# A rebuilt opening, earlier loads of saved states and a last tile in halves, in a fused language-model layer

### Which function is being tuned?

```python
h = jnp.take(L0_tok_W.T, x, axis=0)                # x: 16 x 512 token ids, DIM = 256
# attention slot: a gated input and a linear state space model
n = _layernorm(h)
u = gelu(n @ W_u.T + b_u) * sigmoid(n @ W_g.T + b_g)
uB = u @ Bm                                         # einsum 'btd,hd->tbh', so u @ Bm.T
s = s @ A.T + uB_t                                  # for each of 512 steps, s = 0 at first
y = s @ Cm.T + D
h = h + y
# gated feed-forward with integer weights, SCALE = 1/127, HIDDEN = 768
n = _layernorm(h)
h = h + (silu(n @ wg.T) * (n @ wu.T)) @ wd.T
```

### What was edited?

- **Opening:** the loads are spread otherwise over the two queues, and that of `bm` waits for the last row group of tile 0. TensorE runs five products of zeros first. Seven powers instead of four come ahead of the loop, in between the other work. Each of ScalarE and VectorE has a new order.
- **xT:** tiles 1 and 3 use a second buffer, in `w_ff`, which is not filled yet; up to tile 4 the split of a tile comes at the end of the loop's round before last, instead of at the start of the last.
- **Feed-forward weights:** loaded later and split in six pieces (tiles 3 to 8) instead of three (tiles 2 to 4).
- **GpSimd:** it adds D to a tile two tiles later than before.
- **Phase 2:** SyncE issues the loads of `s_in` ahead of the stores. At the boundary VectorE adds and measures two sets of rows later. The last two products of the last tile are done by halves of its rows, each half added and stored by itself.

```diff
+BV_AHEAD = 4
+FIRST_POWERS = 7
+WARM_UP = 5
+D_LAG = 3
+FIRST_PIECE = 3
...
+        xT_early = w_ff[:, :, 0:KD * COLS].rearrange("p s (k c) -> p s k c", k=KD)
...
+        def x_of(n):
+            return xT_early if n in (1, 3) else xT
...
             load(0, a_t, ld_a)
-            load(1, a_n, ld_a)
-            load(6, b_n, ld_mix)
-            load(5, cm, ld_mix)
-            sp.dma_start(d_row[:, :], d.partition_broadcast(P)).then_inc(ld_small, 16)
-
-            sp.wait_ge(xn_set, 1)
...
+            load(6, b_n, ld_b)
+            load(2, wu, ld_u)
+            sp.wait_ge(first_rows[LAST_GROUP], 16)
+            load(4, bm, ld_bt)
+            sp.dma_start(d_row[:, :], d.partition_broadcast(P)).then_inc(ld_d, 16)
+
+            sp.wait_ge(xn_set, 3)
...
+            def load_next(i):
+
+                sp.wait_ge(plo_set, i - 1)
+                load_bv(i)
...
-            for i in range(2, TILES):
-                sp.wait_ge(plo_set, i - 1)
-                load_bv(i)
-                store(i - 2)
-            for j in range(TILES - 2, TILES):
-                store(j)
-            sp.wait_ge(stored, 16 * TILES)
+            for i in range(2, BV_AHEAD):
+                load_next(i)
+            for j in range(LAST):
+                if j + BV_AHEAD < TILES:
+                    load_next(j + BV_AHEAD)
+                store(j)
+            for g in range(HALVES):
+                sp.wait_ge(out_set, 2 * LAST + g + 1)
+                sp.dma_start(out_v[:, g, 2 * LAST:, :],
+                             tile(LAST)[:, 2 * g:2 * g + 2, :]).then_inc(stored, 16)
+            sp.wait_ge(stored, 16 * (TILES + 1))
...
-            load(2, wu, ld_ug)
-            load(3, wg, ld_ug)
-            load(4, bm, ld_w)
+            load(1, a_n, ld_a)
+            load(5, cm, ld_c)
+            load(3, wg, ld_g)
...
+            pe.wait_ge(warm_set, 1)
+            for n in range(WARM_UP):
+                pe.matmul(up_ps[:, 3, 0:DIM], work[:, 3, 0:P], work[:, 3, 0:DIM], start=True, stop=True)
+
+
             power(0, s_bank)
-            pe.wait_ge(ld_mix, 32)
+            pe.wait_ge(ld_b, 16)
             small(up_ps[:, 0, :], raw[:, 6], raw[:, 0]).then_inc(mix_done, 1)
-            small(up_ps[:, 1, :], raw[:, 6], raw[:, 5]).then_inc(mix_done, 1)
             pe.wait_ge(ident_set, 1)
             power(1, y_bank)
+            pe.wait_ge(ld_c, 16)
+            small(up_ps[:, 1, :], raw[:, 6], raw[:, 5]).then_inc(mix_done, 1)
+            power(2, s_bank)
             small(up_ps[:, 2, :], raw[:, 1], raw[:, 5]).then_inc(mix_done, 1)
-            power(2, s_bank)
+            power(3, y_bank)
             transposes(0)
-            pe.wait_ge(wlo_set, 2)
+            power(4, s_bank)
+            pe.wait_ge(wlo_set, 3)
+            pe.wait_ge(mixlo_set, 2)
+            ug(0, 0)
+            power(5, y_bank)
             pe.wait_ge(mixlo_set, 3)
-            ug(0, 0)
-            power(3, y_bank)
             ug(0, 1)
             transposes(1)
+            power(6, s_bank)
...
+                def last_downs(g):
+
+                    for m in range(KH - 2, KH):
+                        pe.wait_ge(hlo_set, KH * LAST + m + 1)
+                        for s in range(2):
+                            c = s * STATES + g * P
+                            for n, (ws, hs) in enumerate(parts):
+                                mm = pe.matmul(dn_ps[:, g, s, :], hT[:, m % H_SLOTS, hs, c:c + P], w_dn[:, ws, m, :],
+                                               start=False, stop=m == KH - 1 and n == len(parts) - 1,
+                                               skip_group_check=True)
+                    return mm
...
-                down(LAST, KH - 2)
-                down(LAST, KH - 1)
+                last_downs(0).then_inc(half_done, 1)
+                last_downs(1).then_inc(half_done, 1)
...
                 if i < LAST:
                     v_lo(i + 1, 0)
+                if i + 2 <= LAG:
+                    x_lo(i + 2)
+                if FIRST_PIECE <= i < FIRST_PIECE + FF_PARTS:
+                    ff_lo(i - FIRST_PIECE)
...
             true_sum(0, up_ps[:, 2, :])
-            true_add(0, EVEN, xt_ps[:, 0, :])
             true_lo(0)
-            true_stats(0, EVEN)
+            true_rows(0, EVEN, xt_ps[:, 0, :])
...
-            true_rows(1, ODD, y_bank)
 
             for j in range(TILES):
                 hid_mul(j, 0)
+                if j == 0:
+                    true_rows(1, ODD, y_bank)
```

More of the change, by code:

```diff
@@ L21 @@
 GROUPS = COLS // P
+LAST_GROUP = GROUPS - 1
 KD = DIM // P
@@ L106, in build @@
         flat = hres[:, STAGED_TILES * GROUPS:, :].rearrange("p b n -> p (b n)").bitcast(I32)
-        raw_gu = flat[:, 0:4 * HIDDEN].rearrange("p (a k n) -> p a k n", a=2, k=KD)
-        raw_dn = flat[:, 4 * HIDDEN:6 * HIDDEN].rearrange("p (k n) -> p k n", k=KH)
+        raw_ff = flat[:, 0:FF_PARTS * HIDDEN]
+        raw_gu = raw_ff[:, 0:4 * HIDDEN].rearrange("p (k a n) -> p k a n", a=2, k=KD)
+        raw_dn = raw_ff[:, 4 * HIDDEN:].rearrange("p (k n) -> p k n", k=KH)
         xt_ps = ctx.enter_context(nc.psum_tensor("xt_ps", [P, 2, COLS], F32))
@@ L114, in build @@
         s_bank, y_bank = st_ps[:, 0, :], st_ps[:, 1, :]
-        ld_idx, ld_a, ld_ug, ld_mix, ld_w, ld_small, ld_gu, ld_dn = (
-            sem(n) for n in ("ld_idx", "ld_a", "ld_ug", "ld_mix", "ld_w", "ld_small", "ld_gu", "ld_dn"))
+        ld_idx, ld_a, ld_b, ld_c, ld_u, ld_g, ld_bt, ld_bias, ld_d, ld_ff = (
+            sem(n) for n in ("ld_idx", "ld_a", "ld_b", "ld_c", "ld_u", "ld_g", "ld_bt", "ld_bias", "ld_d", "ld_ff"))
+        warm_set = sem("warm_set")
         bv_stored = [sem("bv_stored0"), sem("bv_stored1")]
@@ L175, in build @@
         dn_done = sem("dn_done")
+        half_done = sem("half_done")
         out_set = sem("out_set")
@@ L282, in _ @@
             gather(1, 3)
+            for r in range(GROUPS - 1):
+                gather(2, r)
+            rstd_of(1)
+            gather(2, GROUPS - 1)
             for r in range(GROUPS):
-                gather(2, r)
-            pool.wait_ge(ld_small, 48)
-            for n in range(1, TILES):
+                gather(3, r)
+            pool.wait_ge(ld_d, 16)
+            for n in range(2, TILES):
                 rstd_of(n)
-                add_d(n - 1)
+                if n >= D_LAG:
+                    add_d(n - D_LAG)
                 if n + 2 == SHARED_TILES:
                     pool.wait_ge(pow_done, EARLY_POWERS + 1)
-                    pool.wait_ge(wlo_set, 5)
-                if n + 2 == STAGED_TILES:
-                    pool.wait_ge(fflo_set, 3)
+                    pool.wait_ge(wlo_set, 4)
+                if n + 2 >= STAGED_TILES:
+                    words = (n + 3 - STAGED_TILES) * GROUPS * DIM
+                    pool.wait_ge(fflo_set, min(-(-words // HIDDEN), FF_PARTS))
                 if n + 2 < TILES:
@@ L296, in _ @@
                         gather(n + 2, r)
-            add_d(LAST)
+            pool.wait_ge(xn_set, TILES)
+            for n in range(TILES - D_LAG, TILES):
+                add_d(n)
             pool.wait_ge(lomax_set, FF_PARTS + 1)
@@ L306, in _ @@
         def _(pe):
[L307 to L314, removed]
             def transposes(n):
@@ L362, in ug @@
             def ug(i, m):
-                pe.wait_ge(xlo_set, 2 * i + 2)
                 if i > 0:
                     pe.wait_ge(act_set, 2 * i + m - 1)
-                product(up_ps[:, 2 * m, :], wut, m, xT)
-                product(up_ps[:, 2 * m + 1, :], wgt, m, xT).then_inc(ug_done, 1)
+                for side, w in enumerate((wut, wgt)):
+                    for k in range(KD):
+                        if m == 0 and side == 0:
+                            pe.wait_ge(xlo_set, 2 * i + k + 1)
+                        for n, (ws, rs) in enumerate(SPLIT):
+                            mm = pe.matmul(up_ps[:, 2 * m + side, :], w[:, ws, k, m * P:(m + 1) * P],
+                                           x_of(i)[:, rs, k, :], start=k == 0 and n == 0,
+                                           stop=k == KD - 1 and n == len(SPLIT) - 1)
+                mm.then_inc(ug_done, 1)
             def inputs_of_state(i):
@@ L373, in inputs_of_state @@
                 else:
-                    pe.wait_ge(pow_set, 3)
+                    pe.wait_ge(pow_set, FIRST_POWERS)
                 for k in range(KD):
@@ L377, in inputs_of_state @@
                     if i == 0 and k == 0:
-                        pe.wait_ge(wlo_set, 4)
+                        pe.wait_ge(wlo_set, 5)
                     for s, (w, r) in enumerate(((abt, v_even(i)), (bt, v_odd))):
@@ L436, in _ @@
                     carried(i - 1)
-                if h < LOOP_POWERS and i < LAG:
-                    power(h, y_bank)
                 if i < LAST:
                     ug(i + 1, 0)
-                if h < LOOP_POWERS and i >= LAG:
-                    pe.wait_ge(y_added, i - LAG + 1)
+                if h < LOOP_POWERS:
+                    if i >= LAG:
```

(133 more changed lines are left out.)

10 lines of the change are left out of this document (4 added, 6 removed).

### What did one profiled run look like?

One profiled execution on the slowest core, in us unless ns is written; L12 is line 12 of the kernel. 1 busy time (PEld: TensorE's weight loads), 2 busy tenths in 40 slices (PEclk: granted clock), 3 DMA queues, 4 the chain that ended last, 5 costly groups with the idle time before them and its releaser, 6 DMA issues.

```text
span 610.1 us, 9498 instructions
## 1 busy us (share of the span) xinstructions
PE 582.2 (95%) x3656; PEld 519.5 (85%) x3656; DVE 409.9 (67%) x859; ACT 248.1 (41%) x429; POOL 162.7 (27%) x200
## 2 busy tenths in 40 slices
PE   5889899999999999899998999999999999999996
PEld 4768788999999989788987988988988988988986
DVE  2776787657775533876766777767777776676754
ACT  2435555445444532243342343343343344234342
POOL 6788776767654300100000000000000000000000
PEclk9989999999999999999999999999999999999998
DMA  5622121111210001001011011011011001101001
GB/s 183 207 87 62 56 70 56 61 62 57 74 61 36 19 17 53 18 2 52 1 53 53 2 52 53 2 53 52 3 51 53 28 26 53 46 7 53 36 1 72
DMA packets 16271, 30.17 MB, mean 49 GB/s; under 512 B 2784, under 2 KB 5472, under 8 KB 16224
## 3 DMA queue, kind: packets, MB, share of 16 engines
q1 hardware_dynamic: 11792, 20.35, 9.8%
q0 software_dynamic: 3072, 8.39, 4.7%
q10 hardware_dynamic: 1360, 0.79, 0.5%
HBM read 16.94 MB, written 12.58 MB: 48 GB/s over the span
## 4 chain that ended last, share of the span: by engine, by line
PE 86%; DVE 6%; DMA 2%; issue 2%; ACT 2%; POOL 0%; SPq 0%; DVEq 0%; ACTq 0%; POOLq 0%
PE up_ps L508 27%; PE st_ps L524 14%; PE up_ps L311 13%; PE st_ps L382 8%; PE xt_ps L333 7%; PE xt_ps L324 4%; PE xt_ps L393 3%; PE st_ps L393 3%; PE st_ps L333 3%; PE st_ps L341 2%; DMA s_in<-bv_dram 2%; DVE xT L789 1%; PE up_ps L341 1%; DVE w_ff L820 1%; PE up_ps L464 1%
## 5 line engine op out<-in xcount | busy, mean ns | idle before, releaser
L508 PE MATMUL up_ps<-xT,w_ff 128*128 128x512 f32 x768 | 193.7, 395 | 0.2 <-DVE work L944 0.2
L508 PEld LDWEIGHTS up_ps<-xT,w_ff 128*128 128x128 f32 x768 | 137.6, 188 | 26.0 <-DVE work L944 0.7
L721 ACT ACTIVATE work<-up_ps 128x512 f32<-128x512 f32 x96 | 57.5, 599 | 168.2 <-PE up_ps L508 168.2
L264 POOL TENSOR_SCALAR var_eps<-mv 128x4 f32<-128x4 f32 x32 | 8.0, 251 | 378.0 <-DVE mv L762 377.9
L311 PE MATMUL up_ps<-xT,w 128*128 128x512 f32 x384 | 98.3, 406 | 7.8 <-DVE xT L789 7.8
L944 DVE TENSOR_TENSOR work<-up_ps,work 128x512 f32<-128x512 f32 x96 | 66.1, 688 | 57.3 <-ACT work L721 55.5
L524 PEld LDWEIGHTS st_ps<-w_ff,hT 128*128 128x128 f32 x768 | 98.6, 188 | 4.1
L524 PE MATMUL st_ps<-w_ff,hT 128*128 128x256 f32 x768 | 100.7, 280 | 0.0
L311 PEld LDWEIGHTS up_ps<-xT,w 128*128 128x128 f32 x384 | 71.0, 191 | 24.2 <-DVE xT L789 7.4
L256 POOL DMA_INDIRECT hres<-table,idx x64 | 66.6, 1041 | 19.2 <-issue 17.3
L937 DVE TENSOR_TENSOR hT<-work,hT 128x512 fp32r<-128x512 f32 x96 | 65.6, 683 | 2.2 <-ACT hT L728 0.6
(11 more groups left out here) (87 smaller groups left out, 579.7 us busy)
## 6 DMA issues: line engine op xcount, KB each, us to landing
out<-hres SPq DMA_DIRECT2D x16, 512.0 KB, 3.0
bv_dram<-bv SPq DMA_DIRECT2D x16, 256.0 KB, 2.0
s_in<-bv_dram SPq DMA_DIRECT2D x16, 256.0 KB, 3.3
hres<-table,idx POOLq DMA_INDIRECT x64, 2.8
hres<-w_gate SPq DMA_DIRECT2D x1, 768.0 KB, 4.9
hres<-w_up SPq DMA_DIRECT2D x1, 768.0 KB, 7.4
hres<-w_down SPq DMA_DIRECT2D x1, 768.0 KB, 9.6
raw<-wu ACTq DMA_DIRECT2D x1, 256.0 KB, 3.2
```

Source lines behind the costliest of these rows:

```text
L508: mm = pe.matmul(up_ps[:, 2 * (m % 2) + side, :], w_gu[:, ws, k, c:c + P], xT[:, rs, k, :], start=n == 0, stop=n == KD * len(parts) - 1)
L721: act.activation(silu[:, m % 2, :], up_ps[:, 2 * (m % 2), :], ACT.Silu, scale=SCALE).then_inc(silu_set, 1)
```

### What were the times without the change?

| | before |
|---|---|
| median of 3 runs | 614.3 us |
| the profiled execution, its span | 611.95 us, 610.1 us |
| TensorE busy | 582.2 us (95%) |
| VectorE busy | 409.9 us (67%) |
| ScalarE busy | 248.1 us (41%) |
| GpSimd busy | 162.7 us (27%) |
| TensorE idle for xT in phase 1 (L311) | 7.8 us in 6 waits, longest 2.1 |
| VectorE idle for s_in in phase 2 (L909) | 32.1 us in 13 waits |

### What was predicted before the run?

TensorE was taken to bound the kernel, busy 582.2 of 610.1 us. Gains of 7, 3.5, 4.5, 0.5 and about 1 us sum to 16.5, less about 1: 598.5 us from 614.3, range 593.5 to 604.

### Did it help?

New time over old: 0.957, so faster.

The changed kernel takes 586.94 us (median of 4 runs, 586.08 to 587.28), the kernel before in the same comparison 613.12 us. The ratio is 0.957 (95% interval 0.952 to 0.962), about 26 us faster.

A forecast was written before the change was run, and what follows sets the result against it.

The forecast's parts named there:

- sum of 15 to 16 us: Whole kernel: gains of 16.5 us, less about 1 for new waits, from a median of 614.3 us.
- Waits in phase 2: forecast 4.5 us: Second phase: s_in loads issued a tile earlier remove 4.5 of the 4.9 us TensorE idles between 330 and 560 us.
- Opening: forecast 7 us: Opening: earlier transposes and splits, and powers of A in the holes, make it 7 us less.
- The earlier load of A: Opening: A moved from second in SyncE's queue to the head of ScalarE's lands about 2.5 us sooner.
- The warm-up products: Opening: five products run while TensorE has nothing else to do save some 2 us.
- the cold start: Opening: the first 24 products of 256 columns take 0.47 and 0.30 us each against 0.24 later.
- the wait (2.1 us): Opening: the product of tile 1 waits another 2.1 us for xT.
- the slow product (1.5 us): Opening: the product of tile 1 needs 4.61 us instead of 3.05, in a stretch with granted clock 0.80.
- the strongest way to no gain: TensorE's 0.80 stretch returns longer while gathers set tiles 0 to 2: some 4 us gained, ending at 610.
- Tile loop: forecast 3.5 us: Tile loop: a second buffer lets the split run half a tile ahead, removing waits for xT: 3.5 us less.
- Last tile and boundary: forecast 1.5 us: Boundary: 0.5 us from VectorE's new order; last tile: about 1 us from storing the last rows by halves.
- The 1 us that I took off for new waits: Opening: about 1 us deducted from the summed gains for new waits of the rebuilt opening.

### Why was the prediction wrong in size?

**The main cause of the outcome.** TensorE stopped waiting, and in the opening it stopped running slowly. Its idle time on record fell from 22.6 to 3.0 us. Of the 25.0 us between the two spans (610.1 and 585.1) the opening gave 9.6, the tile loop 4.9, the order of loads and stores in phase 2 8.25, the last tile 1.5, and the boundary between the phases 0.8. Largest among the parts that were tried alone is that order: with it alone the kernel before became 8.25 us shorter in phase 2. The direction and the places were forecast rightly; the sum of 15 to 16 us was too small by 9.

**Waits in phase 2: forecast 4.5 us, measured 8.25.** This is the largest miss, and the step that failed is the price of a wait. The mechanism was right: the load of saved states stood behind a store that waits for the round before. With only that order changed, the stretch fell from 313.69 to 305.44 us, exactly that of the full change; with only that order put back, it rose by 7.9 us. But I took the idle time on record as the cost, and only in one stretch of 230 us, where it is 4.9 us; in the whole phase it is 5.4 us in 11 waits. In fact thirteen of the fourteen rounds from tile 1 to tile 15 were longer by 0.32 to 1.83 us, 8.25 us in all, and two of them show no idle time. Undisturbed, TensorE starts the next group 0.17 us before the recorded end of the last, so every wait costs about 0.2 us beyond its idle time. With the old order put back into the changed kernel it was the same: 13 waits with 5.3 us on record cost 7.9 us. A wait that shows as 0.16 us cost 0.34.

**Opening: forecast 7 us, measured 9.6 up to tile 2.** The earlier load of A was to give 2.5 us. It gave 2.0: without the warm-up products the first real product starts at 5.02 instead of 7.04 us. The kernel loads A in two forms. Before, the first product waited for the one that stood third in SyncE's queue, and that one was moved; then it waits for the other, which kept its place behind the token ids and landed 4.1 us after its issue at 1.22 us. The warm-up products were to give 2 us and gave 0.65: without them the first eight products take 3.3 us instead of 2.1 from start to start, but start 0.6 us earlier. The second group of products, whose 0.30 us each the forecast also put down to the cold start, was slow in the profiled execution and not in two others of the same opening (4.68 us against 3.45 and 3.47); its 1.2 us stand in the 9.6 and are not the change's.

So these two terms were too large, and what was too small was VectorE's and GpSimd's part. In the kernel before, GpSimd adds D at the moment at which VectorE normalizes tile 1, and VectorE then measures tile 2 ahead of splitting tile 1. Both put back into the changed kernel cost 6.6 us by tile 2: 0.9 from the normalization (3.06 us instead of 1.48), the rest from the wait for the split tile (2.99 us on record; part of it is that VectorE waited 1.34 us for a gather, which it does not in the kernel before) and the slow product behind it (5.46 instead of 3.15 us). I had named the wait (2.1 us) and the slow product (1.5 us), but not seen that the two engines' order makes them, nor the 1.7 us in which TensorE waited for xT of tile 0, which a power of A now fills.

The two engines side by side, first in the kernel before, then in the changed one, where GpSimd issues gathers instead of adding:

```profile
25.37 2.97 POOL L274 TENSOR_TENSOR hres<-hres,d_row 128x256 f32<-128x256 f32 x4
25.41 3.08 DVE L782 TENSOR_SCALAR xn<-hres,mv,rstd 128x256 f32<-128x256 f32 x4 [1.14 <-POOL rstd L266]
...
21.95 1.48 DVE L839 TENSOR_SCALAR xn<-hres,mv,rstd 128x256 f32<-128x256 f32 x4 [1.50 <-POOL rstd L290]
22.11 1.23 POOL L280 DMA_INDIRECT hres<-table,idx  x1 [0.20 <-issue]
```

The Trainium skill, GPSIMD Engine Reference, section 8 (Key points), says that GpSimd shares its SBUF interfaces with VectorE and contends with it in VectorE's two-port modes or when VectorE reads two inputs from SBUF. This trace fits: the same four normalizations take 3.08 us beside GpSimd's addition of 2.97 us, and 1.48 us beside its issuing of gathers. Which of VectorE's modes it was no run here shows.

**The clock.** I gave as the strongest way to no gain that TensorE's slow stretch around tile 1 comes back longer. It did not come. In the kernel before TensorE was busy for 3.29, 4.65 and 2.93 us in the three stretches of 5 us from 20 to 35 us, and was granted 0.86 in the last of them and 0.80 in the next; in the changed kernel it is busy for 4.69 us or more of each 5 us from 5 to 40 us, and granted 1.00 throughout. With the old order of two engines put back into the changed kernel it was busy for 2.83 us in one such stretch, and was granted 0.53 in the next, which is nearly all at the lower level of 1.2 GHz. So the denser opening went with the full clock instead of endangering it. The warm-up products have no part in that: without them it was 1.00 as well. The slow stretch is not strictly tied to the code, though. A kernel with the old opening, busy for 2.93 us in the same stretch, once kept 1.00 through it and gained 1.5 us by that, and of twenty later executions of the kernel before four had a mean granted clock of 1.000 and spans of 607.7 to 608.6 us, the sixteen others 0.993 to 0.999 and 608.0 to 612.4 us. What decides between the two stays open.

**Tile loop: forecast 3.5 us, measured 4.9.** Four waits of TensorE for the split of a tile (1.57, 1.56, 0.57 and 0.30 us) were to go. They were the right ones and again priced by idle time on record. The reason given, a second buffer for xT, holds for one of them only: with the single buffer and the late split put back, 2.0 us were lost, 1.5 of them at tile 2. The other three vanished because the split of the feed-forward weights goes in pieces of 768 columns and behind the split of xT; the old piece of 1536 columns took VectorE 2.14 us ahead of it, after 1.66 us of waiting for ScalarE's half. That alone in the kernel before gave 2.6 us between tiles 3 and 8.

**Last tile and boundary: forecast 1.5 us, measured 2.3.** From the transposes of the last tile to the end it was 27.88 instead of 29.37 us (1.5 against 1), and the boundary gave 0.3 and 0.5 us. The 1 us that I took off for new waits hardly existed: apart from the warm-up's start, the changed kernel has 1.8 us of waits on TensorE in all; the one new delay above 0.3 us is the 0.6 us by which the warm-up products hold up the first real product.

Not tried alone: the order of the loads, the seven powers ahead of the loop, the last tile by halves, and the later addition of D and the later measuring of tile 2 one by one. Nor was a part that the excerpt of the diff leaves out: the changed TensorE starts a tile's first products when the first half of its operand is split, where before it waited for both. In the changed kernel the product of tile 1 starts at 26.66 us, while VectorE's split runs to 26.80 us. Their shares are read from the traces only.

### What carries over to other kernels?

Price a wait of the bounding engine from start to start, against an undisturbed instance of the same group, and count all its instances: here each wait cost about 0.2 us more than its idle time on record, and two of thirteen left none. Where a bounding engine waits for an operand, look at what stands just ahead of that operand's producer in its own queue: a measurement for a later tile or a long weight split can often go behind it. A load that feeds the next tile is put ahead of a store, for which nobody waits until the end. And before a slow stretch of one trace is priced, it is looked for in a second execution.

### What did the hardware show unexpectedly?

- An fp32 normalization of 128x256 with one tensor input from SBUF took 0.77 us beside an addition on GpSimd, which itself takes 0.74, and 0.37 us without it (3.06 and 1.48 us for four).
- Behind a wait of 3 us, in a stretch of 5 us with TensorE busy for 2.83, the granted clock was 0.53 for the next 5 us; 12 products took 5.46 instead of 3.15 us, 2.3 us on top of the wait itself. One in four executions of that kernel had a mean granted clock of 1.000.
- Five warm-up products of 256 columns saved 0.65 us only: they begin at 1.2 us and end at about 5.8 by the record, and the first real one follows at 5.60, while without them the first real product starts at 5.02 us, so part of their time is taken from the real work.
